# Image patches put over the partitions by SBUF to SBUF transfers instead of TensorE transposes

**Profiler page.** The page is one execution under the profiler, slowest core; times in us unless marked ns, Lnnn a source line. Parts: engine busy times, 40 slices in busy tenths (PEclk is TensorE's granted clock), DMA queues, the critical chain, the costliest instruction groups (busy, mean ns, idle before and its releaser), DMA issues.

```text
span 1730.1 us, 42090 instructions
## 1 busy us (share of the span) xinstructions
PE 1644.1 (95%) x12912; PEld 1600.7 (93%) x12912; DVE 1397.9 (81%) x3478; ACT 1036.3 (60%) x2957; POOL 731.8 (42%) x1238
## 2 busy tenths in 40 slices
PE   5689999999999999999999999999999999999997
PEld 4589999999999999999999999999999999999986
DVE  3568889888888888888988888888888888888885
ACT  3356666666566665666665666666666666566653
POOL 0225345434444444444543534543444444444452
PEclk9789999999999999999999999999999999999999
DMA  5101111101111101111110111110111110111000
GB/s 157 31 4 46 43 38 44 43 10 44 43 38 44 44 21 32 44 39 42 44 34 18 44 43 38 44 43 11 44 43 38 44 44 21 31 44 41 12 16 21
DMA packets 31628, 66.05 MB, mean 38 GB/s; under 512 B 2892, under 2 KB 28658, under 8 KB 28914
## 3 DMA queue, kind: packets, MB, share of 16 engines
q1 hardware_dynamic: 31602, 65.72, 14.4%
HBM read 47.81 MB, written 17.89 MB: 38 GB/s over the span
## 4 chain that ended last, share of the span: by engine, by line
PE 73%; DVE 18%; issue 6%; ACT 2%; DMA 1%; POOL 0%; DVEq 0%; POOLq 0%; SPq 0%; ACTq 0%
PE feed_forward L620 14%; PE feed_forward L621 13%; PE attention L501 11%; PE attention L502 11%; PE attention L503 11%; DVE h_mid L1186 8%; PE transposing L555 4%; DVE z_norm L1206 3%; PE transposing L672 3%; PE transposing L595 3%; PE transposing L524 3%; PE transposing L547 2%; ACT tanh L951 2%; DVE hid L1229 1%; DVE patches_T_lo L1141 1%
## 5 line engine op out<-in xcount | busy, mean ns | idle before, releaser
L419 POOL TENSOR_TENSOR hid_T_lo<-hid,hid_T_hi 128x273 fp32r<-128x273 f32 x384 | 277.1, 734 | 272.2 <-ACT hid_T_hi L889 272.1
L1229 DVE TENSOR_TENSOR hid<-gated,feed_forward 128x273 f32<-128x273 f32 x384 | 166.2, 433 | 96.3 <-PE feed_forward L621 80.1
L620 PE MATMUL feed_forward<-z_T_hi,w_up_T_hi 128*128 128x274 f32 x768 | 228.6, 315 | 1.3 <-DVE gated L1220 1.3
L620 PE MATMUL feed_forward<-z_T_hi,w_gate_T_hi 128*128 128x274 f32 x768 | 220.4, 305 | 0.0
L389 POOL TENSOR_TENSOR minus_mean<-mean_var,minus_one 98x3 f32<-98x3 f32 x64 | 12.3, 192 | 475.9 <-DVE mean_var L1199 475.9
L621 PE MATMUL feed_forward<-z_T_lo,w_up_T_hi 128*128 128x274 f32 x768 | 210.4, 291 | 0.0
L621 PE MATMUL feed_forward<-z_T_lo,w_gate_T_hi 128*128 128x274 f32 x768 | 210.0, 290 | 0.0
L620 PE MATMUL feed_forward<-hid_T_hi,w_down_T_hi 128*128 128x274 f32 x768 | 203.6, 297 | 2.7 <-POOL hid_T_lo L419 2.7
L889 ACT ACTIVATE hid_T_hi<-hid 128x273 fp32r<-128x273 f32 x384 | 164.5, 428 | 65.3 <-DVE hid L1229 62.3
L621 PE MATMUL feed_forward<-hid_T_lo,w_down_T_hi 128*128 128x274 f32 x768 | 199.5, 290 | 0.0
L951 ACT ACTIVATE tanh<-feed_forward 128x273 f32<-128x273 f32 x384 | 151.8, 395 | 73.3 <-PE feed_forward L621 68.5
(11 more groups left out here) (123 smaller groups left out, 5260.7 us busy)
## 6 DMA issues: line engine op xcount, KB each, us to landing
raw_pixels<-in_x SPq DMA_DIRECT2D x32, 1176.0 KB
out_h<-result SPq DMA_DIRECT2D x64, 196.0 KB
h<-in_txt SPq DMA_DIRECT2D x64, 77.0 KB
out_h<-result SPq DMA_DIRECT2D x64, 77.0 KB
w_stage<-in_L_tok_W_embed SPq DMA_DIRECT2D x1, 768.0 KB, 10.1
result<-in_L_ffn_w_gate SPq DMA_DIRECT2D x1, 768.0 KB, 9.2
result<-in_L_ffn_w_up SPq DMA_DIRECT2D x1, 768.0 KB, 4.8
result<-in_L_ffn_w_down SPq DMA_DIRECT2D x1, 768.0 KB, 4.7
```

The source lines that it names most:

```text
L419: nc.gpsimd.tensor_tensor(hidT[1][:, c, 0:tokens], hid[HID(m_par, c)][:, :], hidT[0][:, c, 0:tokens].bitcast(F32), ALU.subtract).then_inc( ...
L620: nc.tensor.matmul(dst, weights[0], right[0], start=start, stop=False)
L1229: nc.vector.tensor_tensor(hid[HID(m_par, c)][:, :], ga[c % 2][:, :], fb[(2 * c + 1) % 3][:, 0:tokens], ALU.mult).then_inc(hid_done, 1)
```

**Timings so far.**

| | before |
|---|---|
| measured time | 1731.83 us |
| profiled execution, span | 1730.1 us |
| PE busy | 1644.1 us (95%) |
| DVE busy | 1397.9 us (81%) |
| ACT busy | 1036.3 us (60%) |
| POOL busy | 731.8 us (42%) |
| chain of waits that ended last | PE 73%, DVE 18%, issue 6%, ACT 2%, DMA 1% |
| DMA packets | 31628, 66.05 MB, 38 GB/s |
| DMA queue of SyncE | 14.4% of 16 engines' span |

**Reference program.**

```python
# x (64,3,224,224), txt (64,77,256), f32; patch 16, 196 patches, 768 pixels each, dim 256, hidden 768
patches = x.reshape(64,3,14,16,14,16).transpose(0,2,4,1,3,5).reshape(64,196,768)
h = concat([patches @ W_embed + b_embed + pos_embed, txt], axis=1)      # 273 tokens
n = layernorm(h)
q, k, v = n @ Wq.T, n @ Wk.T, n @ Wv.T
y = softmax(q @ k.T) @ v + n
h = h + y / norm(y)
z = layernorm(h)
h = h + (silu(z @ wg.T) * (z @ wu.T)) @ wd.T                            # w* = int32 weights / 127
```

**Modification.** The rows of an image are loaded with the row inside the patch and the channel on the partitions: channels 0 and 1 on 32 partitions of `raw[0]`, channel 2 on 16 partitions of `raw[1]`, 14 x 224 pixels in each. Transfers from SBUF to SBUF then copy the filled partitions to as many further ones, shifted by some pixels, until 128 are filled: twice for `raw[0]` (shifts of 4 and 8 pixels), three times for `raw[1]` (2, 4 and 8). Each partition then holds, at a stride of 16 pixels, one pixel of every patch, and 4 plus 2 taps of 128 pixels make up the 768. The weights of the embedding are loaded in the order that fits. ScalarE and VectorE read the parts straight from `raw` at that stride, in two pieces per image instead of three. The transposes, the moves and their PSUM uses go. Each image has its transfers of its own, three images ahead; the rows of the next image wait until the low parts of the one before are taken.

```diff
-    px_rows = PAIR * channels * grid
-    px_cols = patch * side
-    HALF = patch * patch // 2
-    FILL = ((0, 5), (5, 10), (10, grid))
-    FILLS = 2 * len(FILL)
     HIDS = 4
-    MOVES = 4
-    x_rows = x.rearrange("b c (g i) w -> (b c g) (i w)", i=patch)
+    RUNS = (4, 2)
+    SLABS = tuple([(k, c) for k in range(patch // 4) for c in range(2)] if part == 0 else
+                  [(k, 2) for k in range(patch // 2)] for part in range(2))
+    SPREAD = 64
+    TAPS = sum(RUNS)
+    x_img = x.rearrange("b c (g i) w -> (b c) i g w", i=patch)
+    w_runs = [w_embed.rearrange("(c i k a) d -> c k i a d", c=channels, i=patch, a=run) for run in RUNS]
...
-        raw = sb("raw_pixels", [px_rows, px_cols])
-        pix = sb("patch_pixels", [px_rows, grid, patch * patch])
-        patT = split("patches_T", [P, 2, PAIR * channels * patches])
-        we = split("w_embed", [P, 2 * channels, dim])
+        raw = [sb(f"raw_pixels{i}", [P, grid, side]) for i in range(2)]
+        patT = split("patches_T", [P, TAPS, PAIR * patches])
+        we = split("w_embed", [P, TAPS, dim])
...
-        FILL_NEEDS = [(1 if hi <= grid // 2 else 2) + 2 * half for half in range(2) for _, hi in FILL]
+        def raw_taps(part):
+            return raw[part][:, :, :].rearrange("p g (q j) -> p j g q", j=patch)[:, 0:RUNS[part]]
+        def pat_taps(t, part, par):
+            first = sum(RUNS[:part])
+            return t[:, first:first + RUNS[part], par * patches:(par + 1) * patches].rearrange(
+                "p a (g q) -> p a g q", q=grid)
...
-            sp.dma_start(raw[:, :], x_rows[0:px_rows, :]).then_inc(px_loaded, 16)
-            sp.dma_start(wstage[1][:, :].rearrange("p (c d) -> p c d", d=dim),
-                         w_embed.rearrange("(c p) d -> p c d", p=P)).then_inc(w_loaded[3], 16)
+            def load_rows(image, part):
+                if above_zero(image):
+                    sp.wait_ge(pat_lo, 2 * image - 1 + part)
+                for i, c in enumerate(((0, 1), (2,))[part]):
+                    sp.dma_start(raw[part][i * patch:(i + 1) * patch, :, :],
+                                 x_img[bass.ds(image * channels + c, 1)]).then_inc(px_loaded[part], 16)
+            def spread(image, part, step, width):
+                rows, done = ((2 * patch, 32), (patch, 16))[part]
+                rows <<= step
+                sp.wait_ge(px_loaded[part], SPREAD * image + done + 16 * step)
+                first = RUNS[part] << step
+                sp.dma_start(raw[part][rows:2 * rows, :, 0:width], raw[part][0:rows, :, first:first + width]
+                             ).then_inc(px_loaded[part], 16)
+            def spread_rows(image):
+                spread(image, 0, 0, 220)
+                spread(image, 1, 0, 222)
+                spread(image, 0, 1, 212)
+                spread(image, 1, 1, 218)
+                spread(image, 1, 2, 210)
+            for part in range(2):
+                load_rows(0, part)
+            for part in range(2):
+                for i, (k, c) in enumerate(SLABS[part]):
+                    first = sum(RUNS[:part])
+                    sp.dma_start(wstage[1][i * patch:(i + 1) * patch, :].rearrange("p (a d) -> p a d", d=dim)
+                                 [:, first:first + RUNS[part], :], w_runs[part][c, k]).then_inc(w_loaded[3], 16)
+            spread_rows(0)
             for par in range(2):
                 sp.sem_inc(stored[par], STORES)
             sp.dma_start(wstage[0][:, 0:DC * dim].rearrange("p (c d) -> p c d", c=DC),
                          wq.rearrange("(c p) d -> p c d", p=P)).then_inc(w_loaded[0], 16)
             sp.dma_start(wstage[0][:, DC * dim:2 * DC * dim].rearrange("p (c d) -> p c d", c=DC),
                          wk.rearrange("(c p) d -> p c d", p=P)).then_inc(w_loaded[1], 16)
+            for part in range(2):
+                load_rows(1, part)
+            spread_rows(1)
...
-            sp.wait_ge(px_moved, MOVES)
-            sp.dma_start(raw[:, :], x_rows[px_rows:2 * px_rows, :]).then_inc(px_loaded, 16)
+            for part in range(2):
+                load_rows(2, part)
+            spread_rows(2)
...
-                if kind in (SECOND, ODD):
-                    sp.wait_ge(px_moved, MOVES * (k + 1))
-                    sp.dma_start(raw[:, :], x_rows[bass.ds((k + 1) * px_rows, px_rows), :]
-                                 ).then_inc(px_loaded, 16)
+                if at.refill:
+                    for part in range(2):
+                        load_rows(n + 3, part)
                 par = 0 if kind in (SECOND, ODD, ODD_LAST, END) else 1
                 if at.ahead:
@@ -342,6 +377,8 @@
                         sp.wait_ge(h2_done, 3 * n)
                     sp.dma_start(h[par][0:text, 2, :], txt_rows[bass.ds((n + 1) * text, text), :]
                                  ).then_inc(text_loaded[par], 16)
+                if at.refill:
+                    spread_rows(n + 3)
                 if at.outs:
                     store(n - 2, 1 - par, at.use("out1") + 1)
...
-            def fill(j, pair, use, bank):
-                pe.wait_ge(px_moved, MOVES * pair + FILL_NEEDS[j])
-                lo, hi = FILL[j % 3]
-                if above_zero(use - 1):
-                    pe.wait_ge(tp_split, use - 1)
-                for g in range(lo, hi):
-                    src = pix[:, g, (j // 3) * HALF:(j // 3 + 1) * HALF]
-                    done = nc.tensor.transpose(tp[bank][:, (g - lo) * px_rows:(g - lo + 1) * px_rows], src,
-                                               ident[0:px_rows, 0:px_rows])
-                done.then_inc(transposed, 1)
-            def embed(f, patches_ready):
-                if patches_ready is not None:
-                    pe.wait_ge(tp_split, patches_ready)
-                dst = ab[2][:, 0:PAIR * patches].rearrange("p (b s) -> p b s", b=PAIR)
-                for c in range(channels):
-                    for half in range(2):
-                        done = mm3(dst, [w[:, 2 * c + half, f * P:(f + 1) * P] for w in we],
-                                   [p[:, half, :].rearrange("p (b s) -> p b s", b=PAIR)
-                                    [:, :, c * patches:(c + 1) * patches] for p in patT],
-                                   c == 0 and half == 0, c == channels - 1 and half == 1)
+            def embed(f, images_ready):
+                if images_ready is not None:
+                    pe.wait_ge(pat_lo, 2 * images_ready)
+                for a in range(TAPS):
+                    done = mm3(ab[2][:, 0:PAIR * patches], [w[:, a, f * P:(f + 1) * P] for w in we],
+                               [q[:, a, :] for q in patT], a == 0, a == TAPS - 1)
...
-            for j in range(FILLS):
-                fill(j, 0, j, j % 2)
             pe.wait_ge(we_split, 1)
-            embed(0, FILLS)
+            embed(0, PAIR)
...
                 attend(n, 0)
-                if at.refill:
-                    fill(0, k + 1, at.use("fill0"), at.bank("fill0"))
                 attend(n, 1)
...
-                    embed(0, at.use("fill5") + 1)
+                    embed(0, n + 4)
...
-            def fill_hi(j, use, bank):
-                hi_part(fill_view(patT[0], j), fill_bank(bank, j), transposed, use + 1, tp_hi)
             def tokens_hi(dst, f, use, bank):
                 hi_part(dst[:, f, 0:tokens], tp[bank][:, 0:tokens], transposed, use + 1, tp_hi)
-            def move_pixels(pair, step):
-                half, side_ = step // 2, step % 2
-                cols = slice(side_ * grid // 2, (side_ + 1) * grid // 2)
-                act.wait_ge(px_loaded, 16 * pair + 16)
-                nc.scalar.activation(
-                    pix[:, cols, half * HALF:(half + 1) * HALF].rearrange("r g (i j) -> r g i j", j=patch),
-                    raw[:, :].rearrange("r (i g j) -> r g i j", i=patch, j=patch)
-                    [:, cols, half * patch // 2:(half + 1) * patch // 2, :], ACT.Copy).then_inc(px_moved, 1)
+            def patches_hi(image, par, part):
+                hi_part(pat_taps(patT[0], part, par), raw_taps(part), px_loaded[part], SPREAD * (image + 1), pat_hi)
...
                 if at.refill:
-                    move_pixels(k + 1, 0)
+                    patches_hi(n + 3, 0, 0)
                 weighed_hi(n, 0)
                 if at.refill:
-                    move_pixels(k + 1, 1)
+                    patches_hi(n + 3, 0, 1)
                 weighed_hi(n, 1)
                 if at.ff:
                     tanh(m, 3)
                     hidden_hi(m, 0, 2)
-                if at.refill:
-                    fill_hi(0, at.use("fill0"), at.bank("fill0"))
...
                 if at.refill:
-                    move_pixels(k + 1, 3)
-                    fill_hi(3, at.use("fill3"), at.bank("fill3"))
+                    patches_hi(n + 3, 1, 0)
                 weighed_hi(n, 0)
                 if at.ff:
                     hidden_hi(m, 1, 1)
                     tanh(m, 3)
                 weighed_hi(n, 1)
```

(98 more changed lines are left out.)

**Effect.** Run time went up by 17.8%.

The kernel after takes 2038.86 us (median of four runs, 2037.30 to 2042.72), the kernel before 1731.61 us beside it: ratio 1.1775, 95% interval 1.1758 to 1.1793. It is slower by 307 us, far outside the forecast range.

The account below looks back on a forecast made before the run. The prediction took TensorE, busy 95% of the span, to set the time through the main part. 1732 - 39 (transposes) + 6 (late transfers) + 12 (start) = 1711 us, range 1675 to 1790.

Parts of the forecast that it names:

- The gain of the removed transposes: TensorE's main part: 896 pixel transposes of 73 ns, 65 us, all go; 60% comes back, 39 us.
- The late transfers: Even slot: load plus three dependent hops, about 15 us, tight; 0.1 us lost per image, 6 us in all.
- The forecast's count of 12 us of traffic per image: Transfer engines: 3,584 pieces at about 53 ns need 12 us of an image's 26 us, so that fits.
- The strongest way to the other side: Hops late in every slot, ScalarE stands before the attention's splits: 1.5 us per image, +96 us, 1801 us; slower 0.38.
- The 2 us of a hop beside its traffic: SBUF to SBUF hops: each costs some 2 us beside its traffic, from a store issued at 879.87, over by 882.
- The splits: ScalarE loses its pixel moves, VectorE splits as many elements as before; both help a little, no term in the sum.
- The start: Before the first embedding: two passes of about 15 us through one buffer and two splits, near 35 us: +12 us.

**Why the prediction was wrong.**

The forecast was 1711 us (1675 to 1790), faster; measured were 2038.9 us. It was 1732 - 39 + 6 + 12.

**The gain of the removed transposes, -39 us: right.** The step was 896 x 73 ns = 65 us of TensorE, of which 60% would come back because part of it stood in gaps. With 660 of the 896 left out of the kernel before and nothing else changed, 28.1 of their 48 us came back (58%); at that rate all are worth 38 us.

**The late transfers, +6 us: mis-sized by more than a factor of 20, and the largest part of the loss.** The step put load and hops at about 15 us and 0.1 us lost per image. In one even slot they took 20.3 us: the load 3.7, the hops 3.8, 6.0 and 6.5. They start there at the odd slot's last low part, and ScalarE wants the last piece some 14 us later, although a slot was 26 us long on average before. ScalarE stood 2.16 and 5.67 us there, in order, before work that VectorE and TensorE need, and TensorE's granted clock fell to 0.50 behind its gap of 3.54 us. With the SBUF to SBUF transfers left out the kernel took 1865.2 us, 174 less: about 26 at the start (first embedding out at 32.9 instead of 58.5 us) and 145 in the steady part. With all of them kept but started earlier it took 1900.7 us, and the pace fell from 60.9 to 56.5 us a pair, against 52.1 before, so half of the steady loss came back; ScalarE's wait for these transfers fell from 341 to 147 us. (The same edit moved a low part on VectorE, and no run tried the two apart.) So the main cause is when the chain starts against its length, not the mean load on the transfer engines, which were busy 0.58 of the steady part in the kernel after and 0.62 with the earlier start. The forecast's count of 12 us of traffic per image fitted, and fitting was no argument: in the last 4 us of the last hop the engines were busy 0.92 to 0.94, so the traffic is part of the chain's length. The Trainium skill (DMA: Bandwidth & Descriptors, Anatomy of one DMA) puts a fixed cost of about 2 us on a transfer issued on GpSimd's path, most of it until the write is confirmed. The transfers here are issued by SyncE, and their trace agrees in kind only: the engine share drops between hops (0.42 and 0.52 at 1022 to 1026 us), and no hop of this chain took less than 3.8 us.

The strongest way to the other side named in the prediction was this one, with 1.5 us per image and 1801 us. The mechanism was right. Its size was taken from a guess at the wait, not from the order of the even slot, where at most 14 us (from 837.53 to the high part at 851.11) stood against 15 even by the forecast's own figure. The 2 us of a hop beside its traffic were read from a store whose engine work, traffic included, was over some 2.1 us after its issue; that row does not show them.

**The splits, "as many elements as before; both help a little", 0 us: wrong, and the second half of the loss.** With no spreads in the program the kernel was still 135 us slower than before, though the transposes were gone (some 5 of the 135 are a later start, from the zeroing of the row buffers, which neither the kernel before nor the one after has). With the low parts of the loop then left out on VectorE it took 1721.3 us. What the count of elements hid:

- The stride. Reading one float in 16 in SBUF, ScalarE took 1.59 us for 784 elements against 0.86 us side by side, VectorE 1.54 against 0.97 undisturbed. With the low parts moved to just ahead of those of the weighed values, and no spreads, VectorE's stride alone was worth 90 us (1862.2 against 1772.3 us). By their lengths the longer pieces are 1.6 us a pair of that, about half; they lengthened TensorE's wait in the even slot from 1.44 to 2.27 us, and behind 11 of 18 of the longer ones its clock fell to half. How the rest divides no run separates. With the spreads kept and started earlier, both engines' stride together was worth 37 us (1900.7 against 1863.9 us).
- The port. Before, one operand of these subtractions lay in PSUM, and all of them took their plain 0.49 or 0.59 us. With both operands in SBUF and no spreads one took 3.60 us beside a burst of five operations on GpSimd instead of 0.83, and GpSimd's operations lengthened where VectorE came first (0.85 to 0.995 us on average for one of them). In the kernel after the pieces of 784 elements took up to 2.99 us instead of 1.5. The Trainium skill (SBUF — State Buffer, Who interferes with whom) states this: a VectorE instruction with two SBUF inputs and a GpSimd instruction that reads SBUF exclude each other for a whole instruction, and issue order decides who waits. The traces agree, in both directions, but here the wait lasted through all five of GpSimd's operations and not only through the first. At the moved places a first operand from PSUM instead of SBUF saved 5.5 us of the total only (1766.7 against 1772.3 us); at the places of the change no run prices the port by itself.

What is left over: without spreads and low parts the kernel gains 10 us, not 38. Some 6 us are its later start (34.5 against 28.1 us), which comes from the zeroing of the row buffers in that run (first load issued 6.7 us later); ScalarE's strided high parts, 1.59 and 0.90 us in the middle of each slot, are the likely rest, and weren't tried alone.

**The start, +12 us: mis-sized.** Two passes through one buffer put the first embedding out at 58.5 us instead of 28.1: +30. The forecast counted two passes of about 15 us from the start of the run. The two first patch sets were ready only 20.3 and 42.7 us into the run for their larger part, and 28.2 and 50.5 us for the smaller, so the passes took 28 and 22 us. The first pass has a term that the forecast put at nothing: the queue issued 16 loads of the embedding's weights, 7.4 us, before the first spread.

The sum with the terms as the runs give them: 1732 - 38 + 174 + 172 = 2040. The 174 are the transfers with their share of the start; the 172 are no measurement of their own but what is left (1865.2 - 1731.6 + 38): the new splits, and some 5 us of later start that come from the zeroing of the row buffers in the run without transfers and not from the change.

**What to carry to other kernels.**

A chain of dependent transfers is judged by its length against the shortest distance between the place that frees its buffer and the place that wants the data, slot by slot, not by traffic against the mean period; where it doesn't fit, start it earlier before making it lighter. On a queue that issues in order, count also what is issued ahead of the chain. When the source of an operation moves, count its access pattern and where its operands lie, not its elements alone: a PSUM source turned into a strided SBUF source made the low parts 1.6 times as long (172 against 107 us) and set them against GpSimd. A gap on TensorE can be paid twice, as behind the one of 3.54 us here the clock stood at half.

**What the hardware showed that was not expected.**

- A stride of 64 bytes in SBUF: ScalarE 2.0 ns per element against 1.1, VectorE 2.0 against 1.2 (784 elements). The Trainium skill (SBUF — State Buffer, the note on cachelines in the section on the DMA port swizzle) says that each access which crosses into a new 16-byte line pays; the two sets of rows agree in direction.
- One VectorE subtraction of 392 strided elements took 0.83 or 3.60 us by where it fell against GpSimd; with the low parts moved up to 3.94 us.
- Averaged over all packets of a run, one took 110 ns when all patch pixels came from DRAM in pieces of 784 to 896 bytes, at an engine share of 0.84, and 68 ns when most went from SBUF to SBUF at 0.55.
- With the low parts moved and strided, TensorE's clock went to half behind 11 of 18 waits of 2.27 us, and stayed at 1.00 behind all waits of 1.44 us without the stride. With the transfers started earlier it went to half behind 5 of 22 waits of 1.28 us.
